# A reordered beginning with seeded PSUM banks, later scatters and a single-step end in a four-layer recurrent kernel

## The chip, the cores and the metric

The kernel runs on one core of one Trainium2 chip. The time is the device time of one execution in microseconds; the profiled execution has a span of its own, from its first to its last instruction.

## What is computed

The input x has 128 sequences of 64 steps with 256 features; cond has 128 rows of 256. Four layers are applied, each added to its input (x = x + layer(x)):

```
L0  z = sigmoid(xz_t + h@U_z + cond@C_z + b_z);  r = sigmoid(xr_t + h@U_r + cond@C_r + b_r)
    hh = tanh(xh_t + (r*h)@U + cond@C + b);      h = (1-z)*h + z*hh        # h starts at 0
L1  xk, xr = x + (x_previous_step - x) * maa_k / maa_r
    slot = expert(token)*512 + running count within the expert; rows over the capacity are dropped
    y = (relu(xk_in_slot @ w_key[e])**2) @ w_value[e], read back by slot;  out = sigmoid(xr@w_recept) * y
L2  h = tanh(h*(1-alpha) + sigmoid(h@Wh + x_t@Wz + b) * x_t)               # h starts at cond
L3  h = tanh(h@Wh + x_t@Wx + b)                                            # h starts at cond
```

There are 16 experts of 512 slots. L0, L2 and L3 are recurrences over the 64 steps.

## The kernel before

Everything lies with features on the 128 partitions, so a step is two halves (K = 2) of 128 columns. Two steps make a pair; NP is 32 pairs. Products with x are made for a pair at once from operands split into a high and a low fp32r part (three products each, `prod_split`, 12 matmuls of 256 columns); products with a recurrent state are fp32 (`prod32`, 8 matmuls of 128 columns in the trace).

**Order.** Each engine has its own program, written out by hand, and runs it in order; semaphores join them. There are three stages.

*Stage A* (pairs 0 to 31, `pair_a` on each engine) is L0. TensorE makes, step by step, the r product (line 358), the z product, four projection matmuls of the next pair, the candidate product (with r*h), the rest of the projections (14 matmuls, line 373), and a transpose of an earlier step's row (line 405). The three gates have two PSUM banks each, one for the pair in work and one for the next. ScalarE takes the sigmoids and the tanh (line 689), splits x (line 628) and copies the row out (`row_out`, line 635). VectorE makes r*h (line 1007), z*hh, the new h (line 1021), and adds the conditioning v2 into the next pair's banks (`add_cond`, line 935); TensorE's r, z and candidate products of a pair wait for that add (`cond_in`). GpSimd adds h to x (line 1243), forms the difference to the step before (line 1246) and scatters the mixed row into its slot in memory (line 1252).

*The beginning* of stage A: the sync queue loads cond, vec, x of pair 0, the three x weights as one 768 KB load, the recurrent weights, more x, and then fills 8 MB of rows with zeros. ScalarE's queue loads the token ids and the three conditioning matrices (line 609). TensorE warms up on zeros (line 384), makes the conditioning products, waits after the first of them for the routing count (`total`, line 399), and then the projections of pair 0. VectorE computes expert ids, the one-hot, one running-count scan (line 883) and its total, splits the weights (`low_matrix`), and adds the conditioning to the banks. The placement into slots (`place`) is spread over the first steps (`spare`). Scatters start when step 3 is done (three at once), one a step from there.

*Stage B* runs the 16 experts, on TensorE alone limited by its matmuls. Before it, and between it and stage C, the gate of L1 (`receptance`) is made for pairs whose L0 output is ready; each needs a delta, a mix (`mix_r`, line 970) and two splits.

*Stage C* runs L1's gating, L2 and L3 pipelined by pairs (`pair_c`, `over_pairs`). It opens with `first_pair`: rows of y are gathered (line 1296) and turned (`turn_y`, line 520), step 0 and 1 of L2 take their input product in fp32 from x directly (`single2`), later pairs by `proj2`. `step2` and `step3` are the recurrent products of L2 and L3, `gate2`/`state2` (lines 807, 813) and `state3` (line 819) their activations, `proj3` the x product of L3. L3 runs about one pair behind L2, so the loop ends with pairs 32 and 33 in which only L3 is left. The last output pair is added by one VectorE op (line 1213) and stored.

## Time and profile before

| | |
|---|---|
| median of 3 runs | 838.95 us (834.97 to 840.86) |
| the profiled execution | 838.04 us, span 836.3 us |
| TensorE busy in the span | 96% |
| VectorE, ScalarE, GpSimd busy | 76%, 53%, 34% |
| mean granted TensorE clock | 0.989 |

Step 1 of stage A begins at 23.2 us of the span, stage A ends near 347, the experts run from 362 to 558, stage C from there to the end. In the rows, a line gives start and duration in us, the engine (PE is TensorE, DVE VectorE, ACT ScalarE, POOL GpSimd), the source line, the operation, output and inputs, and the count of instructions merged in it; in square brackets stands the idle time of the engine before it and what ended that.

### The profile page before, as it was taken

To read this page: it belongs to the slowest core of one execution; us is meant where nothing else is said; L and a number is where in the kernel's file an instruction comes from. 1 tells how busy PE (TensorE), PEld (TensorE's weight loads), DVE (VectorE), ACT (ScalarE), POOL (GpSimd) and SP (SyncE) were. 2 spreads that over 40 slices of the span, in tenths; PEclk is the share of its full clock that TensorE was granted. 3 is DMA by queue.
4 is the path that set the end of the run, shared out by engine and by line. 5 is a ranking of instruction groups with operands and counts; after the bars stand their busy time and mean duration, and the time that the engine had idled before them with its cause. 6 is when DMAs were issued, how large, how long until landed. Compare 5 with 4: busy or idle time off the path is not lost.

```text
span 836.3 us, 19259 instructions
## 1 busy us (share of the span) xinstructions
PE 803.5 (96%) x6448; PEld 777.0 (93%) x6448; DVE 631.7 (76%) x1433; ACT 441.2 (53%) x1037; POOL 287.5 (34%) x302
## 2 busy tenths in 40 slices
PE   8899999999999999689999999997999999999995
PEld 7899999999999999678899889886999999999995
DVE  6877777777777778777668667766988898887773
ACT  3233333333333334357666666753676767676664
POOL 1265555555555555510000000015334353534411
PEclk8999999999999999889999999999999999999999
DMA  9844360000000000046545545312344444445543
GB/s 324 281 126 120 112 244 25 25 25 25 25 25 31 25 25 25 26 139 201 167 143 192 176 149 177 126 56 84 73 106 87 101 91 98 95 93 106 118 81 63
DMA packets 50931, 88.01 MB, mean 105 GB/s; under 512 B 5074, under 2 KB 29785, under 8 KB 50898
## 3 DMA queue, kind: packets, MB, share of 16 engines
q1 hardware_dynamic: 39714, 62.02, 22.4%
q0 software_dynamic: 10608, 24.77, 14.3%
q10 hardware_dynamic: 576, 0.82, 0.3%
q8 instruction: 17, 0.28, 0.1%
q14 instruction: 16, 0.13, 0.1%
HBM read 46.05 MB, written 41.68 MB: 105 GB/s over the span
## 4 chain that ended last, share of the span: by engine, by line
PE 54%; DVE 2%; ACT 1%; issue 1%; DMA 1%; POOL 0%; ACTq 0%; POOLq 0%
PE bank L373 15%; PE bank L358 13%; PE bank L487 11%; PE bank L475 11%; PE bank L464 2%; PE bank L520 2%; DMA yrow<-yrows,slot_i 0%; DVE xrs L912 0%; DMA yrows<-yo 0%; ACT h L819 0%; DVE rr L1121 0%; DVE xr L970 0%; DVE xs L1133 0%; POOL dx L1259 0%; DVE pre L1144 0%
## 5 line engine op out<-in xcount | busy, mean ns | idle before, releaser
L358 PE MATMUL bank<-h,wm 128*128 128x128 f32 x2048 | 250.9, 275 | 4.1 <-ACT h L819 3.3
L358 PEld LDWEIGHTS bank<-h,wm 128*128 128x128 f32 x2048 | 239.0, 192 | 5.6 <-ACT h L819 3.9
L373 PE MATMUL bank<-xsp,wr 128*128 128x256 f32 x1152 | 167.9, 290 | 0.0
L1296 POOL DMA_INDIRECT yrow<-yrows,slot_i x64 | 75.1, 1173 | 228.1 <-DMA yrows<-yo 202.3
L373 PEld LDWEIGHTS bank<-xsp,wr 128*128 128x128 f32 x1152 | 145.4, 190 | 0.0
L1243 POOL TENSOR_TENSOR xs<-xs,h 128x256 f32<-128x256 f32 x63 | 47.0, 747 | 154.7 <-DVE h L1021 154.7
L487 PE MATMUL bank<-wvr,hidr 128*128 128x256 f32 x768 | 95.9, 284 | 0.0
L475 PE MATMUL bank<-einr,wkr 128*128 128x512 f32 x384 | 93.2, 396 | 1.1 <-DVE einr L912 1.1
L487 PEld LDWEIGHTS bank<-wvr,hidr 128*128 128x128 f32 x768 | 93.1, 192 | 0.1
L475 PEld LDWEIGHTS bank<-einr,wkr 128*128 128x128 f32 x384 | 70.0, 188 | 19.5 <-ACT hrel L749 4.5
L1305 POOL DMA_DIRECT2D out<-h x31 | 30.2, 974 | 135.8 <-ACT h L819 124.2
L635 ACT ACTIVATE row<-bank 128x256 f32<-128x256 f32 x64 | 24.5, 383 | 96.4 <-PE bank L405 96.4
L358 PE MATMUL bank<-rg,wm 128*128 128x128 f32 x512 | 68.3, 276 | 4.4 <-DVE rg L1007 4.1
L1252 POOL DMA_INDIRECT rows<-row,slot_i x64 | 67.4, 1053 | 14.3 <-issue 9.6
L358 PEld LDWEIGHTS bank<-rg,wm 128*128 128x128 f32 x512 | 62.5, 191 | 6.1 <-DVE rg L1007 5.2
L935 DVE TENSOR_TENSOR bank<-bank,v 128x512 f32<-128x512 f32 x96 | 63.6, 692 | 4.2 <-PE bank L373 4.2
L1139 DVE TENSOR_TENSOR gz<-g,xs 128x128 f32<-128x128 f32 x128 | 33.4, 290 | 33.7 <-ACT g L807 33.4
L1246 POOL TENSOR_TENSOR dx<-xs 128x256 f32<-128x256 f32 x63 | 55.9, 887 | 4.9
L1007 DVE TENSOR_TENSOR rg<-rg,h 128x128 f32<-128x128 f32 x128 | 34.3, 307 | 25.4 <-ACT rg L689 25.3
L373 PE MATMUL bank<-x3s,wr 128*128 128x256 f32 x384 | 53.1, 287 | 0.0
L373 PE MATMUL bank<-x2s,wr 128*128 128x256 f32 x372 | 51.6, 287 | 1.5 <-DVE x2s L912 1.5
L689 ACT ACTIVATE hh<-bank 128x256 f32<-128x256 f32 x64 | 24.6, 385 | 52.8 <-PE bank L358 52.8
(107 smaller groups left out, 1304.5 us busy)
## 6 DMA issues: line engine op xcount, KB each, us to landing
rows<-zeros SPq DMA_DIRECT2D x4, 2048.0 KB
wkv<-w_key SPq DMA_DIRECT2D x16, 512.0 KB, 4.5
wkv<-w_value SPq DMA_DIRECT2D x16, 512.0 KB, 5.3
ein<-rows SPq DMA_DIRECT2D x16, 512.0 KB, 3.9
out<-xs SPq DMA_DIRECT2D x32, 256.0 KB, 2.8
out<-h POOLq DMA_DIRECT2D x31, 256.0 KB, 4.3
yrows<-yo SPq DMA_DIRECT2D x15, 512.0 KB, 3.5
xs<-x SPq DMA_DIRECT2D x29, 256.0 KB, 2.7
```

Source lines behind the costliest of these rows:

```text
L358: mm = pe.matmul(dst(o), w[:, k, o * P:(o + 1) * P], rhs(k), start=start and o == 0 and k == 0, stop=k == K - 1, skip_group_check=True)
L373: mm = pe.matmul(pair_of(bk)[:, o, :, :], wr[:, m, a, k, o * P:(o + 1) * P], rhs(b, k), start=(o, k, a, b) == (0, 0, HI, HI), stop=False, ...
L475: mm = pe.matmul(HB[f % 2][:, :], wkr[:, u, a, k, f * P:(f + 1) * P], einr[:, b, k, :], start=k == 0 and (a, b) == (HI, HI), stop=k == K - ...
L487: mm = pe.matmul(OB[2 * u + s // 2][:, (s % 2) * D:(s % 2 + 1) * D], hidr[:, a, f, s * P:(s + 1) * P], wvr[:, u, b, f, :], start=f == 0 an ...
L935: dve.tensor_tensor(bk[:, :], bk[:, :], v2[:, g, :, :, :].rearrange("p k s b -> p (k s b)"), ALU.add).then_inc(cond_in[g], 1)
L1007: dve.tensor_tensor(rg[:, k, :], rg[:, k, :], hp[:, half(k)], ALU.mult).then_inc(rh_ready, 1)
L1139: dve.tensor_tensor(gz[:, half(k)], g2[:, half(k)], xs[:, bass.ds(t * W + W + k * B, B)], ALU.mult)\
L1243: pool.tensor_tensor(xs[:, at(t)], xs[:, at(t)], h[:, 1 - u, :], ALU.add).then_inc(x1_ready, 1)
L1246: pool.tensor_tensor(dx[:, u, :], xs[:, at(t - 1)], xs[:, at(t)], ALU.subtract).then_inc(dx_ready, 1)
L1252: pool.indirect_dma_start(rows, bass.IndirectOffsetOnAxis(slot_i[:, t:t + 1], axis=0), row[:, u, :], None, bounds_check=last_slot, oob_is_ ...
L1296: pool.indirect_dma_start(yrow[:, u, :], None, yrows, bass.IndirectOffsetOnAxis(slot_i[:, t:t + 1], axis=0), bounds_check=zero_row, oob_is ...
L1305: pool.dma_start(out[:, bass.ds(n * 2 * W, 2 * W)], h3[:, 2 * q:2 * q + 2, :].rearrange("p s w -> p (s w)"), accum_op=ALU.add).then_inc(su ...
```

## The change

**Loads.** The sync queue brings x of pair 0, the x weights of z, the ids, vec, the x weights of h and of r, x of pair 1, the recurrent weights, and x of pairs 2 to 5; ScalarE's queue brings cond and the conditioning matrices, all in the order z, h, r.

**Beginning.** Nine warming products become four, followed by six products of zeros into the gates' banks. ScalarE writes the conditioning plus bias straight into the banks of pair 0 (`seed_first`) before the projections accumulate on it. Step 0 has no recurrent products: h is z*hh. The sigmoid and tanh of step 0 follow the projections. Pair 1 is projected within step 1 (36 matmuls) and still gets its conditioning by `add_cond`. The count product moves into step 2, the scan is cut in two halves after steps 0 and 1, and `place` moves to steps 3 to 6.

**Seeds.** From pair 2 on, ScalarE copies v2 into each gate's bank (`seed`) in the odd step of the pair that used that bank last: r and z behind the z sigmoid, h behind the row copy. The projections accumulate on it, and TensorE waits for `seeded` and no longer for `cond_in`.

**Scatters.** They begin when step 7 is done, two a step until none is behind (step 13). Rows 4 to 9 have a buffer of their own, `row_more`.

**Last stage.** At its start, step 1's y is turned into another bank, ahead of the first gate's products; VectorE's delta and mix for pair 9 move behind the second inner step, and ScalarE's split behind the second state. At its end, the last pair takes its L3 input product from x directly, in fp32 (`single3`, with L3's x weights loaded once more, 256 KB), `state3` of step 58 comes first on ScalarE, and the last two steps are added and stored one by one.

The core of the diff:

```diff
+SLOTS = 6
+LATE = 10
...
+        FIRST = 6
+        ORDER = (1, 2, 0)
...
-            sp.dma_start(xs[:, 0:W], cond).then_inc(c_in, 16)
-            sp.dma_start(vec[:, :, :], vecs).then_inc(c_in, 16)
             sp.dma_start(xs[:, pair(0)], x[:, 0:2 * W]).then_inc(x0_in, 16)
-            sp.dma_start(wsrc[:, 0:3, :, :], smats[:, 0:3, :, :]).then_inc(ws_in, 16)
+            sp.dma_start(wsrc[:, S_Z, :, :], smats[:, S_Z, :, :]).then_inc(ws_in[S_Z], 16)
+            sp.dma_start(id_i[:, :], ids).then_inc(id_in, 16)
+            sp.dma_start(vec[:, :, :], vecs).then_inc(vec_in, 16)
+            sp.dma_start(wsrc[:, S_H, :, :], smats[:, S_H, :, :]).then_inc(ws_in[S_H], 16)
+            sp.dma_start(wsrc[:, S_R, :, :], smats[:, S_R, :, :]).then_inc(ws_in[S_R], 16)
+            sp.dma_start(xs[:, pair(1)], x[:, 2 * W:4 * W]).then_inc(x1_in, 16)
             sp.dma_start(wm[:, U_R:U_H + 1, :, :], mats[:, U_R:U_H + 1, :, :]).then_inc(um_in, 16)
-            sp.dma_start(xs[:, W + 2 * W:W + FIRST * 2 * W], x[:, 2 * W:FIRST * 2 * W]).then_inc(x_in, 16)
+            sp.dma_start(xs[:, W + 4 * W:W + FIRST * 2 * W], x[:, 4 * W:FIRST * 2 * W]).then_inc(x_in, 16)
...
             load_rows(0, 0)
+            sp.dma_start(wx, smats[:, S_L3, :, :]).then_inc(wx_in, 16)
             sp.dma_start(wz, smats[:, S_L2, :, :]).then_inc(wz_in, 16)
...
+            for t in range(T - 2, T):
+                sp.wait_ge(out_ready, t - (T - 2) + 1)
+                sp.dma_start(out[:, t * W:(t + 1) * W], xs[:, at(t)]).then_inc(last_stored, 16)
...
+                                   start=not seeds and (o, k, a, b) == (0, 0, HI, HI), stop=False, skip_group_check=True)
...
-            keep_warm(9, zeros)
-
-
-            pe.wait_ge(c_in, 32)
-            for g, m in enumerate((C_R, C_Z, C_H)):
-                pe.wait_ge(cm_in[m], 16)
-                prod32(lambda o: gates[g][1][:, half(o)], wc[:, m, :, :], lambda k: xs[:, half(k)], True)\
+            keep_warm(4, zeros)
+            pe.wait_ge(prime_set, 1)
+            for g in ORDER:
+                for part in range(2):
+                    pe.matmul(gates[g][0][:, part * D:(part + 1) * D], zeros_r[:, 0:P], zeros_r[:, :],
+                              start=part == 0, stop=True, skip_group_check=True)
+
+
+            pe.wait_ge(c_in, 16)
+            for g in ORDER:
+                pe.wait_ge(cm_in[g], 16)
+                prod32(lambda o: gates[g][1][:, half(o)], wc[:, g, :, :], lambda k: xs[:, half(k)], True)\
                     .then_inc(v_mm, 1)
-                if g == 0:
-
-                    pe.wait_ge(consts, 4)
-                    pe.wait_ge(total_ready, 1)
-                    pe.matmul(MISC[:, 0:E], lower[:, :], total[:, :], start=True, stop=True).then_inc(before_mm, 1)
+
+            def count_before():
+                pe.wait_ge(consts, 4)
+                pe.wait_ge(total_ready, 1)
+                pe.matmul(MISC[:, 0:E], lower[:, :], total[:, :], start=True, stop=True).then_inc(before_mm, 1)
...
+            def project_x(g, n, q, x, first=0, last=6 * K):
+
+                seeds = not isinstance(n, int) or n != 1
+                if first == 0:
+                    if seeds:
+                        pe.wait_ge(seeded[g], 1 if isinstance(n, int) and n == 0 else n)
+                    else:
+                        pe.wait_ge(v_ready, (1, 2, 3)[g])
+                return prod_split(gates[g][q], (S_R, S_Z, S_H)[g], x, first, last, seeds)
...
                     more = exists(n + 1)
+                    if isinstance(t, int) and t == 0:
+                        continue
+                    start = isinstance(t, int) and t == 1
                     for g, (m, done) in enumerate(((U_R, r_mm), (U_Z, z_mm), (U_H, c_mm))):
-                        if s == 0:
-                            pe.wait_ge(cond_in[g], n + 1)
-                        if g == 2:
+                        if s == 0 and isinstance(n, int) and n == 1:
+                            pe.wait_ge(cond_in[g], 1)
+                        if g == 2 and start:
+                            pe.wait_ge(x_lo, 2)
+                            project_x(0, 1, 1, xn).then_inc(proj_mm[0], 1)
+                        elif g == 2:
+                            if isinstance(t, int) and t == 2:
+                                count_before()
...
+            for i, g in enumerate(ORDER):
+                pe.wait_ge(ws_lo, i + 1)
+                project_x(g, 0, 0, split_of(xsp[:, 0, :, :, :, :])).then_inc(proj_mm[g], 1)
...
+                turn_y(0, 0, 1, 1, bank[3:4])
                 pe.wait_ge(wz_in, 16)
                 single2(0)
                 step2(0, 0, 0)
-                turn_y(0, 0, 1, 1)
...
+            def single3(t, q, s):
+                pe.wait_ge(x3_ready, t + 1)
+                prod32(step_of(Q[q], s), wx, lambda k: xs[:, t * W + W + k * B:t * W + W + (k + 1) * B], start=s == 0)
+
+            def last_pair(t, q):
+                step2(t, q, 0)
+                step3(t - 3, q, 1)
+                proj3(NP - 2, 1 - q)
+                step2(t + 1, q, 1)
+                step3(t - 2, 1 - q, 0)
+                pe.wait_ge(wx_in, 16)
+                single3(t, q, 0)
+                step3(t - 1, 1 - q, 1)
+                single3(t + 1, q, 1)
+                step3(t, q, 0)
+                step3(t + 1, q, 1)
...
-            act.dma_start(id_i[:, :], ids).then_inc(id_in, 16)
-            for m in (C_R, C_Z, C_H):
+            act.dma_start(xs[:, 0:W], cond).then_inc(c_in, 16)
+            for m in ORDER:
                 act.dma_start(wc[:, m, :, :], cmats[:, m, :, :]).then_inc(cm_in[m], 16)
...
+                if isinstance(t, int) and 4 <= t < LATE:
+                    dst = row_more[:, t - 4, :]
+                else:
+                    wait_past(act, scat[u], sent * 16)
+                    dst = row[:, u, :]
+                act.activation(dst, TR[:, 0:D], ACT.Copy).then_inc(row_ready, 1)
...
+            def seed(g, q, t):
+
+                act.wait_ge((r_sig, z_sig, c_tanh)[g], t if g == 0 else t + 1)
+                act.activation(gates[g][q][:, :], v2[:, g, :, :, :].rearrange("p k s b -> p (k s b)"), ACT.Copy)\
+                   .then_inc(seeded[g], 1)
...
+                        if begin and t == 0:
+                            if g == 0:
+                                continue
+                            act.wait_ge(proj_mm[g], 1)
+                        else:
+                            act.wait_ge(mm, t)
...
+                        if g == 1 and s == 1 and exists(n + 2):
+                            seed(0, q, t)
+                            seed(1, q, t)
                     if exists(t - 1, end=T):
                         row_out(t - 1, (2 * q + s - 1) % 4, i - 1 if q == s == 0 else i)
+                    if s == 1 and exists(n + 2):
+                        seed(2, q, t)
+                    if begin and t == 0:
+                        split_x(1, 1)
+                        keep_v(0)
...
+            for g in ORDER:
+                act.wait_ge(ws_in[g], 16)
+                split_matrix(g)
+                act.wait_ge(vec_in, 16)
+                seed_first(g)
...
+            def last_pair(n, q, i):
+                t = 2 * n
+                state3(t - 4, q, 0, i - 1)
+                high_x3(n - 1)
+                gate2(t, q, 0)
+                state2(t, 0)
+                state3(t - 3, q, 1, i - 1)
+                gate2(t + 1, q, 1)
+                state3(t - 2, 1 - q, 0, i)
+                state2(t + 1, 1)
+                state3(t - 1, 1 - q, 1, i)
+                state3(t, q, 0, i)
+                state3(t + 1, q, 1, i)
...
-            high_xr(RA, 0, 1, 2)
             gate2(1, 0, 1, Q)
             state2(1, 1)
+            high_xr(RA, 0, 1, 2)
...
+            low_matrix(ORDER[0])
+            route_ids()
+            low_matrix(ORDER[1])
+            route_ones()
+            low_matrix(ORDER[2])
...
-                if t < 3:
-                    place(t + 1)
+                if t < 2:
+                    running(t)
+                if 3 <= t < 7:
+                    place(t - 3)
...
+                    if isinstance(t, int) and t == 0:
+                        dve.wait_ge(z_sig, 1)
+                        dve.wait_ge(c_tanh, 1)
+                        for k in range(K):
+                            dve.tensor_tensor(hn[:, half(k)], zg[:, k, :], hh[:, k, :], ALU.mult).then_inc(h_ready, 1)
+                        low_x(1, 1)
+                        spare(0)
+                        continue
...
-                    if exists(n + 1):
-                        if s == 0:
-                            add_cond(0, n + 1, 1 - q)
-                        else:
-                            add_cond(1, n + 1, 1 - q)
-                            add_cond(2, n + 1, 1 - q)
+                    if isinstance(t, int) and t == 1:
+                        for g in range(3):
+                            add_cond(g, 1, 1)
+                        low_x(2, 0)
...
-            for s in range(2):
-                first_y(s)
+            first_y(0)
             low_xr(EARLY + 4, 1, 0)
-            ahead_xr(RA - 1)
+            first_y(1)
             inner(0, 0)
             gate_y(1, 1)
             add_y(1)
             add_h2(0, 0)
             low_x2(1)
             inner(1, 1)
+            ahead_xr(RA - 1)
...
-            dve.wait_ge(h3_ready, T + 1)
-            dve.tensor_tensor(xs[:, pair(n)], xs[:, pair(n)], h3[:, 2:4, :].rearrange("p s w -> p (s w)"),
-                              ALU.add).then_inc(out_ready, 1)
+            for t in range(T - 2, T):
+                dve.wait_ge(h3_ready, t + 2)
+                dve.tensor_tensor(xs[:, at(t)], xs[:, at(t)], h3[:, 2 + t % 2, :], ALU.add).then_inc(out_ready, 1)
...
+                    if t == SLOTS + 1:
                         pool.wait_ge(slots_ready, 1)
                         pool.wait_ge(zfill, 16 * (ZPARTS + 1))
-                        scatter(0, 0, 0)
-                        scatter(1, 1, 0)
-                    scatter(t - 1, (2 * q + s - 1) % 4, i - 1 if q == s == 0 else i)
+                    while t > SLOTS and sent[0] < min(t, 2 * (t - SLOTS)):
+                        scatter(sent[0], sent[0] % 4, sent[0] // 4)
+                        sent[0] += 1
```

`running(0)` and `running(1)` are the half scans; the second also makes `total`. `keep_v(g)` writes v2 for gate g, as before, but in steps 0 and 1.

## Rows read from the trace of the kernel before

**Rows 1.** Table of stretches: length, busy time of each engine, clock, DMA share, GB/s

```profile
60.00:335.00 275.00, 274.44 (x2390) 273.08 (x2389) 206.13 (x546) 99.68 (x248) 146.03 (x164) 1.00 0.17 57
```

**Rows 2.** Timeline of an odd step in stage A: TensorE, ScalarE, VectorE

```profile
167.08 1.95 PE L358 MATMUL bank<-h,wm 128*128 128x128 f32 x16
...
172.10 1.17 PE L358 MATMUL bank<-h,wm 128*128 128x128 f32 x9
...
169.06 0.39 ACT L689 ACTIVATE zg<-bank 128x256 f32<-128x256 f32 x1 [0.51 <-PE bank L358]
170.43 0.39 ACT L689 ACTIVATE hh<-bank 128x256 f32<-128x256 f32 x1 [0.98 <-PE bank L358]
...
171.36 0.49 DVE L1021 TENSOR_TENSOR h<-hh,wh 128x128 f32<-128x128 f32 x2
```

**Rows 3.** TensorE's waits: waiting group, releaser, us in total, times, longest

```profile
PE bank L358 <- DVE rg L1007: 4.1, 5, 1.1
```

**Rows 4.** Timeline of TensorE, beginning, and step 5

```profile
1.28 4.19 PE L384 MATMUL bank<-zeros 128*128 128x128 f32 x18 [1.28 <-DVE zeros L861]
5.28 1.08 PE L358 MATMUL bank<-xs,wc 128*128 128x128 f32 x8
9.11 0.58 PE L399 MATMUL bank<-total,lower 128*128 128x16 f32 x2 [2.75 <-DVE total L886]
...
12.94 5.66 PE L373 MATMUL bank<-xsp,wr 128*128 128x256 f32 x36
...
23.23 1.95 PE L358 MATMUL bank<-h,wm 128*128 128x128 f32 x16
...
46.44 1.95 PE L358 MATMUL bank<-h,wm 128*128 128x128 f32 x16
```

**Rows 5.** Timeline at the start of the last stage, TensorE and VectorE

```profile
580.49 1.68 PE L373 MATMUL bank<-xrs_odd,wr 128*128 128x256 f32 x12 [2.01 <-DVE xrs_odd L912]
...
571.28 0.88 DVE L970 SCALAR_TENSOR_TENSOR xr<-dx,vec,xs 128x256 f32<-128x256 f32 x2
```

**Rows 6.** Timeline at the end, TensorE and ScalarE

```profile
820.19 2.05 PE L358 MATMUL bank<-h,wm 128*128 128x128 f32 x16 [1.23 <-ACT h L819]
...
830.07 1.16 PE L358 MATMUL bank<-h,wm 128*128 128x128 f32 x8 [0.78 <-ACT h L819]
...
819.51 0.62 ACT L819 ACTIVATE h<-bank,vec 128x128 f32<-128x128 f32 x2
```

**Rows 7.** Table of stretches, beginning (columns as in rows 1)

```profile
0.00:8.00 8.00, 5.08 (x26) 4.89 (x26) 4.97 (x8) 2.12 (x3) 4.08 (x11) 1.00 0.73 230
8.00:10.00 2.00, 0.89 (x4) 0.92 (x5) 1.77 (x5) 0.37 (x1) 0.00 (x0) 0.68 1.02 420
10.00:15.00 5.00, 5.00 (x25) 5.00 (x25) 3.05 (x4) 4.11 (x10) 0.00 (x0) 0.50 1.03 361
```

**Rows 8.** Timeline of ScalarE, splits of the three x weights

```profile
9.63 1.67 ACT L618 ACTIVATE wr<-wsrc 128x512 fp32r<-128x512 f32 x3 [1.87 <-DMA wsrc<-smats]
```

**Rows 9.** Conditioning matrices' tile: issues, their first and last start, landing

```profile
L609 ACTq DMA_DIRECT2D wc<-cmats x3: 453/453/454, 1.3 to 2.2; - x3
...
DMA to landing us min/median/max: 2.9/5.5/8.1
```

**Rows 10.** Page, groups: count, busy us, mean ns, idle before and releaser

```profile
L1243 POOL TENSOR_TENSOR xs<-xs,h 128x256 f32<-128x256 f32 x63 | 47.0, 747 | 154.7 <-DVE h L1021 154.7
...
L935 DVE TENSOR_TENSOR bank<-bank,v 128x512 f32<-128x512 f32 x96 | 63.6, 692 | 4.2 <-PE bank L373 4.2
```

**Rows 11.** Timeline of VectorE, the running count

```profile
6.46 2.29 DVE L883 TENSOR_TENSOR_SCAN count<-carry,onehot 128x1024 f32<-128x1024 f32 x1
```

**Rows 12.** Timeline of TensorE, end of stage A

```profile
338.34 1.13 PE L358 MATMUL bank<-rg,wm 128*128 128x128 f32 x8 [0.67 <-DVE rg L1007]
```

**Rows 13.** Groups of ScalarE by form (columns as in rows 10)

```profile
L641 ACT ACTIVATE wkr<-wkv 128x1024 fp32r<-128x1024 f32 x16 | 16.9, 1058 | 0.0
L628 ACT ACTIVATE xsp<-xs 128x512 fp32r x24 | 15.0, 626 | 0.0
```

141 lines of the change are left out of this document (76 added, 65 removed).

## The prediction

> **What bounds the kernel now.** I read the table of stretches first. From 60 to 335 us TensorE is busy 274.44 of 275 us [rows 1]: a step of the first recurrence takes 172.10 − 167.08 = 5.02 us and holds nothing but matmuls end to end [rows 2]. So work taken off VectorE there is worth nothing by itself; only the places where TensorE stands can give something. The list of TensorE's waits has few: five for `rg`, 4.1 us together, of which three stand in steps 1 to 3 and two at the end of that stage [rows 3]. The timeline shows where the rest is: the beginning, up to the first matmul of step 1 at 23.23 us [rows 4], the start of the last stage with its wait until 580.49 [rows 5], and the end, where TensorE stands 1.23 us at 820.19 and the chain runs out in lone steps until 830.07 [rows 6]. The expert stage in the middle is not touched.
>
> **The beginning.** Before, the first product with the conditioning runs at 5.28, then TensorE stands 2.75 us until 9.11, for the routing count; the other conditioning products follow, and the 36 projection matmuls take 5.66 from 12.94 on [rows 4]. The change moves the count behind step 1, puts loads in the order of use, seeds banks so that no VectorE add stands between projection and sigmoid, and drops the 24 recurrent matmuls of step 0 (h is zero).
>
> *When data land.* By 8.0 us 1.84 MB have moved (230 GB/s), by 10.0 2.68 MB [rows 7]. ScalarE's queue must bring cond and three matrices (0.90 MB); if the sync queue, whose first 0.9 MB is the same sort of load, shares evenly, that is done by bytes at 7.9. The 0.77 MB weight load had 1.96 MB in it and ahead of it, 8.3 us by bytes, and was first used at 9.63 [rows 8]: 1.3 for landing. So the last conditioning matrix (r) lands near 9.2. The other end: before, the third matrix was issued at 2.2 and landed 8.1 later, at 10.3, with 0.80 MB on that queue [rows 9]; at its pace of 0.256 MB in 3 us, 0.1 MB more gives 11.4. I take 9.2: no 768 KB load now runs beside these four.
>
> *From there.* TensorE does the conditioning matmuls for r last: 8 in 1.08 us, or 8 × 0.233 = 1.9 at the pace of the first 18 (4.19 us) [rows 4]. Then 36 projection matmuls: three times 12 at 1.5 us (the row of 12 shows 1.68 with its tail [rows 5]) is 4.4, or 5.66 as before. Step 1 thus starts at 14.6 at best, at 16.8 with both slow. I take 15.8: the slow pace through r's product and the first third of the splits, since TensorE is busy from 9.2 on. Beside this, VectorE's chain ends at about 12.5 (split of z at 7.5 with its matrix, id chain 1.7, split of h, one-hot 1.2, split of r, 0.7 to 0.9 a split), and the recurrent weights at about 12.1 (1.14 MB still ahead of 1.84, so 10.8 by bytes, and 1.3), so neither sets it.
>
> *The clock.* After the stand of 2.75 us the granted clock was 0.68 on the mean of 8 to 10 us and 0.50 (1.2 GHz) from 10 to 15, with TensorE busy all of these 5 us [rows 4, 7]. The new order has three shorter stands, waiting for z, h and r in turn. The Trainium skill, "TensorE: Matmul & The Clock Gate", Part 1, says that the throttled clock is the default and activity lifts it, and the trace agrees. By that rule alone, with four warming matmul pairs in place of nine and data in drips, conditioning and splits would all run slowly and step 1 would start at 16.8; with the clock kept it would be 14.6.
>
> *Steps 1 to 4.* Step 1 carries 36 projections in place of 18: r and z 1.7 (a row of 16 shows 1.95 with its tail [rows 2]), 12 splits 1.5, candidate 0.9, 24 splits 2.9, transposes 0.2, together 7.2. Step 2 now waits for the count: VectorE does h, three adds of 0.69 [rows 10], one split and the second half scan (2.29 / 2 = 1.15 [rows 11]) before `total`, ending 9.65 after step 1 began, where TensorE would want it at 8.8; with the little matmul, 1.0 lost. Steps 3 and 4 are 5.02 each plus 0.2 for the spread placement. In steps 1 to 3 before, VectorE had adds, a split and a placement between two gates, and TensorE stood for it: 2.3 of the 4.1 for `rg`, since the other two are 1.1 and 0.67 [rows 3, 12]. Each of these steps now loses its one or two adds of 0.69, so I keep 0.2. From step 1 to step 5 that makes 7.2 + 6.0 + 5.02 + 5.2 = 23.4, where before it is 46.44 − 23.23 = 23.21 [rows 4]. Net of the beginning: 23.23 − 15.8 − 0.2 = **7.2 us** (ends 3.9 and 8.4).
>
> *Scatters.* They start after step 7 in place of step 3, two a step. GpSimd waits for h 154.7 us over 63 steps, 2.5 a step, ahead of its xs add [rows 10], and a second scatter of about 1 us fits in that: behind it on the queue stands the next xs add, for which VectorE's h write waits, and it still comes in time. Row 10 on ScalarE waits for scatter 6 once, by some 0.2; its cover is the 0.4 before the next sigmoid. Cost nothing; if that cover is gone, under 1 us once.
>
> **The seeds in the steady state.** The adds of 0.692 us leave VectorE, but for three [rows 10]; 90 copies of 128x512 into PSUM, three a pair, come to ScalarE. No row shows one; nearest is the split from SBUF to SBUF, 0.626 [rows 13], and three such take 1.67 in a row [rows 8], so two take 1.1. In an odd step both stand behind the z sigmoid, and the tanh is queued behind them: z starts at 169.06 and gives way 0.3 later, the tanh starts at 170.43, so 1.08 is free [rows 2]. If they are late, the next are tanh, h at 171.36, and TensorE's next r product, which starts at 172.10, about 0.4 after the first half of h is there [rows 2]. Seed three sits after the row copy and has the same 0.4 to the candidate. I cost all three at nothing, covered by that 1.08 + 0.4. If the cover is gone each pair pays, 30 times.
>
> **End of the first stage.** The 0.67 stand at 338.34 [rows 12] follows two adds (2 × 0.69 less overlap) and a mix on VectorE; without the adds it goes: **0.6** (ends 0 and 0.7, since the chain of residual splits behind it may take it back).
>
> **Start of the last stage.** VectorE did a delta (a 512-column op, 0.68 like the add) and a mix (0.88, until 572.16) ahead of the first inner gate [rows 5]; they now come after the second. The gather that starts it all lands at the same time, but y of step 1 goes to its own bank ahead of the first gate's products. Walking it through from the first turned y at 565.3, with 1.5 for 12 split matmuls and 0.9 for 8 fp32 ones: receptance to 567.0, second turn to 567.3, the first gate's two products to 569.0; sigmoid 0.6, inner 1.1 and tanh 0.3 end at 570.8, while TensorE does the second product, the turns of pair 1 and a receptance until 571.8, so the second gate's product waits for nothing. VectorE adds y of pair 1 until 572.0, ScalarE splits it behind a receptance's sigmoid until 573.1, VectorE until 573.8; then the second inner to 574.8, the moved delta and mix to 576.4, ScalarE's split to 577.0, y of pair 2 to 577.8, add of h to 578.1 and the last split to 578.8. There the receptance that waited until 580.49 starts: **1.6** (ends 0.5 and 2.2: the moved work is now late for this one).
>
> **The end.** The h3 of step 58 was ready to be computed at 818.0 but stood on ScalarE behind a split and a gate, at 819.51, and TensorE stood 1.23 [rows 6]; it now comes first. The last x3 product no longer needs the pair's split: it is an fp32 product of one step (0.9) done while TensorE waited anyway. In the new order step 59's product starts at 818.9 as the gate's ends, x3 of pair 30 at 820.0, the last gate's product at 821.4; steps 60, 61, 62 follow at 822.3, 824.1 and 825.9, each with the 0.9 of a single product ahead of it or the 0.6 of a tanh behind, and the last product starts at 827.5 and not 830.07, and the last add has 256 in place of 512 columns (0.42 for 0.69): **3.0** (ends 2.4 and 3.4). The extra 256 KB weight load goes out far earlier, behind the first rows load; nothing waits on it.
>
> **Sum.** 7.2 + 0.6 + 1.6 + 3.0 = 12.4 off the profiled execution's 838.04 (span 836.3) is 825.6; that execution is 0.9 below the median 838.95, so **826.0**. Ends of the likeliest case: 838.95 − 14.7 = 824 and 838.95 − 6.8 = 832. About 1% (8.4 us, 830.6) is what a measurement can tell from no change.
>
> **Rivals.**
> - *Forecast as summed*, 824 to 829: 0.72.
> - *The beginning is set by the slow end*: r's matrix at 11.4, half clock, step 1 at 11.4 + 1.9 + 5.66 = 19.0. Then the beginning gives 3.9, the sum 9.1, and the time is 830. For it: the landing row [rows 9]. Against: the bytes that move by then. 0.13.
> - *What is reordered does not shorten*: only step 0's 24 matmuls (2.6) and the end (3.0) count, the rest is taken back at the stage borders: 833. Against it speak the waits, which have named releasers. 0.08.
> - *The other side: seeds hold the tanh.* Place: ScalarE in every odd step. If a seed costs what ScalarE's 1024-column copies cost (1.06 us [rows 13]), two are 2.1, late by 1.0, less 0.4 of slack: 0.6 × 30 = 18 and the time is 844. It eats the whole gain from 0.95 us a seed on. 0.05, since the nearest row has 0.626. The Trainium skill, "ScalarE: Activation LUTs", Rules for kernel authors, says to do adds on VectorE and not ScalarE; by that rule this move is the wrong way, but here the rows have ScalarE's copy no dearer than VectorE's add.
> - The small rest, 0.02, is a larger gain.
>
> Faster by over 1%: 0.83, within 1%: 0.12, slower: 0.05.
>
> **What would show it.** First r product of step 1 at 14.6 to 16.8; step 5 near 39; a stand of about 1 us for `total` in step 2; steps of 5.02 with tanh no later than 1.4 after z; no 0.67 stand at the end of the stage; the stand ahead of the receptance ended 1.6 earlier against the first gather; last product 2.6 earlier against the last gates. I am wrong if odd steps are longer than even ones, or step 1 starts after 18.

## The result, and the profile after

| | before | after |
|---|---|---|
| median, 5 runs each (us) | 838.95 (834.97 to 841.0) | 829.97 (828.8 to 830.88) |
| profiled execution, and its span (us) | 838.04, 836.3 | 829.99, 828.2 |
| predicted, with the ends of the likeliest case | | 826.0 (824 to 832) |

The ratio is 0.9885 with a 95% interval of [0.985, 0.992]: faster by 1.1%, as forecast in direction, but 8 to 9 us instead of 12.4. The two traces tell where each microsecond came and went, since the same work can be found in both.

| place in the traces (TensorE) | before | after | sooner by |
|---|---|---|---|
| first product of step 1 | 23.23 | 15.16 | 8.07 |
| step 5 | 46.44 | 38.92 | 7.52 |
| step 8 | 61.52 | 55.32 | 6.20 |
| first product of the experts | 362.41 | 354.41 | 8.00 |
| first gathered row turned, last stage | 565.29 | 559.32 | 5.97 |
| split x3 product of pair 29 | 815.51 | 808.82 | 6.69 |
| last product | 830.07 | 821.50 | 8.57 |
| end of the span | 836.3 | 828.2 | 8.1 |

The gain does not grow from place to place. It falls in steps 5 to 8, rises 1.8 before the experts and falls 2.0 within them, although nothing of the experts was edited.

TensorE's timeline of the beginning, after (start, duration, engine, line, operation, count; in brackets the idle time before it and its releaser), answers to [rows 4]:

```profile
15.16 1.95 PE L375 MATMUL bank<-h,wm 128*128 128x128 f32 x16
...
22.30 1.95 PE L375 MATMUL bank<-h,wm 128*128 128x128 f32 x16
25.06 0.37 PE L421 MATMUL bank<-total,lower 128*128 128x16 f32 x2 [0.81 <-DVE total L1008]
...
33.61 1.95 PE L375 MATMUL bank<-h,wm 128*128 128x128 f32 x16
...
38.92 1.95 PE L375 MATMUL bank<-h,wm 128*128 128x128 f32 x16
...
41.75 1.16 PE L375 MATMUL bank<-rg,wm 128*128 128x128 f32 x8 [0.41 <-DVE rg L1134]
...
44.62 1.95 PE L375 MATMUL bank<-h,wm 128*128 128x128 f32 x16
...
49.64 1.95 PE L375 MATMUL bank<-h,wm 128*128 128x128 f32 x16
...
52.45 1.16 PE L375 MATMUL bank<-rg,wm 128*128 128x128 f32 x8 [0.39 <-DVE rg L1134]
...
55.32 1.95 PE L375 MATMUL bank<-h,wm 128*128 128x128 f32 x16
...
60.34 1.95 PE L375 MATMUL bank<-h,wm 128*128 128x128 f32 x16
```

Take the distances between the step starts. Steps 4, 5 and 7 take 5.31, 5.70 and 5.68 us in place of the 5.02 of an undisturbed step, such as the last one here. VectorE's timeline in steps 4 and 5 names the cause:

```profile
33.48 1.77 DVE L1017 TENSOR_TENSOR count<-count,before 128x1024 f32<-128x1024 f32 x1
35.64 0.55 DVE L1134 TENSOR_TENSOR rg<-rg,h 128x128 f32<-128x128 f32 x2 [0.39 <-DVE count L1017]
...
39.19 1.76 DVE L1020 TENSOR_TENSOR count<-count,onehot 128x1024 f32<-128x1024 f32 x1
40.99 0.91 DVE L1134 TENSOR_TENSOR rg<-rg,h 128x128 f32<-128x128 f32 x2
```

The reset product `rg` of the next step is queued behind the placing operation of 1.8 us, and TensorE waits for `rg`. In step 5 `rg` starts right behind it and itself takes 0.91 in place of 0.49; in step 4 another 0.39 pass that this queue does not explain. In step 7 the last placing operations, 2.2 us together, stand ahead of `rg` in the same way.

At the border to the experts, TensorE's timeline after shows receptances behind waits, and then the first expert:

```profile
345.28 2.93 PE L390 MATMUL bank<-xrs,wr 128*128 128x256 f32 x12 [1.74 <-DVE xrs L1034]
350.36 1.69 PE L390 MATMUL bank<-xrs,wr 128*128 128x256 f32 x12 [2.15 <-DVE xrs L1034]
351.88 1.87 PE L503 MATMUL bank<-ident,ein 128*128 128x128 f32 x8
354.41 7.76 PE L514 MATMUL bank<-einr,wkr 128*128 128x512 f32 x24 [0.65 <-DVE einr L1034]
```

Twelve equal products take 2.93 us and then 1.69, and 24 expert products take 7.76. Before, it was the receptances alone that took long, and the 24 products took 5.70:

```profile
347.18 2.91 PE L373 MATMUL bank<-xrs,wr 128*128 128x256 f32 x12
...
352.35 2.05 PE L373 MATMUL bank<-xrs,wr 128*128 128x256 f32 x12 [2.00 <-DVE xrs L912]
357.42 2.93 PE L373 MATMUL bank<-xrs,wr 128*128 128x256 f32 x12 [3.02 <-DVE xrs L912]
...
362.41 5.70 PE L475 MATMUL bank<-einr,wkr 128*128 128x512 f32 x24 [1.15 <-DVE einr L912]
```

The table of stretches gives the reason (stretch, length, TensorE's busy time and count, granted clock, DMA share, GB/s); first after, then before:

```profile
352.00:355.00 3.00, 2.35 (x11) 0.50 0.07 27
355.00:358.00 3.00, 3.00 (x9) 0.50 0.89 312
```

```profile
354.00:357.00 3.00, 0.40 (x2) 0.50 0.27 94
357.00:360.00 3.00, 2.58 (x12) 0.50 0.48 174
```

A granted clock of 0.50 is the lower of the two levels, 1.2 GHz. In both kernels it fell after TensorE had stood there. Before, slow stretches covered waits and receptances (the one at 347.18 too, with 0.50 from 348 to 350). After, they covered one receptance (0.50 from 346 to 348) and the first expert, with TensorE busy all the time.

### The profile page after: what moved, and what is told of

Read it like the earlier page. It is cut to its first block, busy times and chain, and to the rows that moved or that the text cites. A ratio compares the mean times of both kernels' runs of the same rounds, so it can differ in the third digit from the quotient of the medians.

```text
span 828.2 us, 19280 instructions
## 1 busy us (share of the span) xinstructions
PE 801.7 (97%) x6424; PEld 774.6 (94%) x6424; DVE 569.9 (69%) x1338; ACT 485.2 (59%) x1131; POOL 287.5 (35%) x302
## 4 chain that ended last, share of the span: by engine, by line
PE 55%; DMA 1%; DVE 1%; ACT 1%; issue 1%; POOL 0%; ACTq 0%; POOLq 0%
PE bank L390 15%; PE bank L375 14%; PE bank L514 11%; PE bank L526 11%; PE bank L559 2%; PE bank L503 2%; DMA yrow<-yrows,slot_i 1%; DMA yrows<-yo 0%; DVE xrs L1034 0%; ACT h L912 0%; ACT xrs L721 0%; DVE xr L1087 0%; DVE x2s L1034 0%; DVE x3s L1034 0%; DVE einr L1034 0%
## 5 line engine op out<-in xcount | busy, mean ns | idle before, releaser
L1427 POOL DMA_INDIRECT yrow<-yrows,slot_i x64 | 71.2, 1112 | 228.3 <-DMA yrows<-yo 203.4
L1374 POOL TENSOR_TENSOR xs<-xs,h 128x256 f32<-128x256 f32 x63 | 58.4, 927 | 144.1 <-DVE h L1148 133.9
L514 PE MATMUL bank<-einr,wkr 128*128 128x512 f32 x384 | 95.2, 402 | 0.7 <-DVE einr L1034 0.7
L701 ACT ACTIVATE row<-bank 128x256 f32<-128x256 f32 x58 | 22.2, 383 | 88.1 <-PE bank L427 88.1
L1383 POOL DMA_INDIRECT rows<-row,slot_i x58 | 61.1, 1053 | 12.7 <-issue 9.0
L900 ACT ACTIVATE g<-bank,vec 128x128 f32<-128x128 f32 x128 | 40.0, 364 | 23.2 <-PE bank L375 22.9
L833 ACT ACTIVATE hidr<-hsq 128x512 fp32r<-128x512 f32 x64 | 40.2, 628 | 19.7 <-DVE hsq L1203 19.7
L751 ACT ACTIVATE bank<-v 128x512 f32<-128x512 f32 x90 | 51.4, 597 | 0.0
```

Of the source, the lines that this page charges most:

```text
L514: mm = pe.matmul(HB[f % 2][:, :], wkr[:, u, a, k, f * P:(f + 1) * P], einr[:, b, k, :], start=k == 0 and (a, b) == (HI, HI), stop=k == K - ...
L751: act.activation(gates[g][q][:, :], v2[:, g, :, :, :].rearrange("p k s b -> p (k s b)"), ACT.Copy)\
L833: act.activation(hidr[:, HI, f, :], hsq[:, f % 2, :], ACT.Copy).then_inc(hid_hi, 1)
L900: act.activation(g2[:, half(k)], pair_of(banks[q])[:, k, s, :], ACT.Sigmoid, bias=vec[:, V_B2, k:k + 1]).then_inc(g_sig, 1)
L1374: pool.tensor_tensor(xs[:, at(t)], xs[:, at(t)], h[:, 1 - u, :], ALU.add).then_inc(x1_ready, 1)
L1383: pool.indirect_dma_start(rows, bass.IndirectOffsetOnAxis(slot_i[:, t:t + 1], axis=0), row_more[:, t - 4, :] if 4 <= t < LATE else row[:, ...
```

## Theory and rivals

The theory has three parts. **Placing**: the moved routing operations cost 1.3 us in steps 5 to 8 and 0.3 before. **Clock**: the gain and loss around the experts, and most of what is missing at the start of the last stage, is work that happened to run at 1.2 GHz. **End**: something behind the last product takes back 0.5 us. The rivals: VectorE's and GpSimd's interference for the first, a late load or split for the second, the order of the last stage's beginning being worth little whatever the clock, and the two small stores at the end.

## Experiments

The kernel after ran in the first session only. In the three later ones the kernel before had medians of 840.97, 842.76 and 841.57 us in place of 838.95. So a median that stands 2 us from 829.97 shows little by itself, and what an edit is worth is read from the traces.

**Filling the waits before the experts.** Products of the identity by itself, whose results nobody reads, stand in the waits:

```diff
+                    if isinstance(t, int) and t == T - 1:
+                        keep_warm(7, ident, 4)
...
             for n in range(2, EARLY):
+                keep_warm((7, 9)[n - 2], ident, 4)
                 receptance(n, 0, MISC, 1)
             turn_in(0, 0, 0)
+            keep_warm(2, ident, 4)
```

> The kernel after, with products of the identity by itself put into TensorE's waits between stage A and the experts (27 products of 128x128, some 0.22 us each by the sixteen-instruction products of a step, 1.95 us). Clock theory: the first 24 products of expert 1 took 7.76 us after and the same work 5.70 us before because the granted clock stood at 0.50 there after the waits of 1.74 and 2.15 us before two receptances, and not for any wait; with the waits filled the 24 products take 5.7 again and the span falls by about 2 us, to some 826 (time 828). Rival, a late load or split of the first expert's rows or weights: the products' first start stays and they still take 7.8, no gain; the added work may then cost up to 0.5. In both cases the steps of stage A and all of the last stage stay as they are.

Measured: 825.76 us (824.24 to 828.93), ratio to before 0.9834 [0.9793, 0.9875]; span 823.7. The timeline and stretches of this kernel:

```profile
349.84 1.68 PE L390 MATMUL bank<-xrs,wr 128*128 128x256 f32 x12 [1.39 <-DVE xrs L1039]
351.36 1.04 PE L506 MATMUL bank<-ident,ein 128*128 128x128 f32 x8
352.23 0.61 PE L401 MATMUL bank<-ident 128*128 128x128 f32 x4
353.57 5.74 PE L517 MATMUL bank<-einr,wkr 128*128 128x512 f32 x24 [0.73 <-DVE einr L1039]
```

```profile
352.00:355.00 3.00, 2.27 (x14) 1.00 0.36 93
355.00:358.00 3.00, 3.00 (x14) 1.00 1.04 401
```

The clock stays at 1.00, the same 24 products take 5.74 us, and they still start 0.73 behind `einr`. No load was late; the clock it was. The median stands 4.2 below the kernel after, and 3.9 below the fourth experiment, which ran in the same session and differs from the kernel after in its last store only. That is more than the 2 expected; in this profile the last stage was also free of slow stretches, which the edit doesn't reach.

**Filling the waits before the last stage.**

```diff
+                keep_warm(2, ident, 1)
                 receptance(EARLY + 2, 0, REC[0], 2)
+                keep_warm(8, ident, 1)
                 pe.wait_ge(o_ready, E * 2)
```

> The kernel after, with ten such products put into the two waits ahead of the last stage (0.63 us before the receptance of pair 6, 1.93 us for the first gathered rows). Clock theory: after that wait the twelve products of the next receptance took 2.40 us and the eight of the first step's input product 1.74, where they took 1.66 and 1.05 before; with the wait filled they take 1.66 and 1.05 again, and about 1.4 us of the predicted 1.6 comes back, so the steady part of the last stage starts 0.8 to 1.4 us sooner. Rival, the chain of VectorE and ScalarE through the first gates is what sets it: those products are faster but the receptance that ends the beginning of the stage still starts at the same distance from the first gather (18.2 us), gain 0 to 0.3.

Measured: 828.92 us (827.58 to 829.82), ratio 0.9867 [0.9828, 0.9906]. First after, then with the wait filled:

```profile
559.49 2.40 PE L390 MATMUL bank<-xrs_odd,wr 128*128 128x256 f32 x12
...
562.11 1.74 PE L375 MATMUL bank<-xs,wm 128*128 128x128 f32 x8
...
574.24 1.68 PE L390 MATMUL bank<-xrs_odd,wr 128*128 128x256 f32 x12 [2.21 <-DVE xrs_odd L1034]
```

```profile
558.85 1.61 PE L390 MATMUL bank<-xrs_odd,wr 128*128 128x256 f32 x12
...
560.52 1.06 PE L375 MATMUL bank<-xs,wm 128*128 128x128 f32 x8
...
571.88 2.58 PE L390 MATMUL bank<-xrs_odd,wr 128*128 128x256 f32 x12 [2.15 <-DVE xrs_odd L1036]
```

Half right. The products behind the filled wait run in 1.61 and 1.06, and the receptance that ends the beginning starts 13.2 us after the first gathered row in place of 14.9 (my "18.2" in the expectation was a slip). But that receptance stands behind a wait of 2.15 us which was left unfilled, and now it ran slowly itself (2.58). Whether the filling moved a slow stretch there is not shown: the next experiment fills nothing, and its profile has the same two values (1.61 behind the open wait, then 2.89).

**Cutting the placing finer.**

```diff
-                if 3 <= t < 7:
-                    place(t - 3)
+                if 2 <= t < 8:
+                    place(t - 2)      # copy | add | 5/8 multiply | rest, half sum | half sum | last four
```

> The kernel after, with the placing of the rows cut finer and moved to where VectorE idles: the copy and a third of the last part after step 2, the add after 3, five eighths of the multiply after 4, the rest and half of the sum over experts after 5, the other half after 6, the last four after 7. Theory of the placing: the stalls of 0.29, 0.68 and 0.66 us in steps 4, 5 and 7 come from the 1.8 to 2.2 us of placing ahead of the next step's reset product on VectorE; with pieces that fit the idle 1.22 us of an even and 1.82 of an odd step they go, step 9 starts 1.3 to 1.6 us sooner than 60.34 and the time falls by as much. Rival, GpSimd's and VectorE's interference (VectorE's operations take longer while GpSimd works): the pieces are slowed as well, and half or more of the 1.6 stays.

Measured: from step 1 to step 9 it takes 44.19 us (14.49 to 58.68) in place of 45.18, so 0.99 of the 1.6 came back. The median, 829.88 us (826.10 to 830.44), shows nothing of it, because single executions differ by 4 us. Steps 4 and 5 keep 0.35 and 0.27. VectorE's row in step 4, and GpSimd's beside it:

```profile
34.55 1.04 DVE L1144 TENSOR_TENSOR rg<-rg,h 128x128 f32<-128x128 f32 x2 [0.71 <-ACT rg L767]
```

```profile
32.78 1.64 POOL L1384 TENSOR_TENSOR xs<-xs,h 128x256 f32<-128x256 f32 x1 [3.11 <-DVE h L1158]
34.50 0.74 POOL L1387 TENSOR_TENSOR dx<-xs 128x256 f32<-128x256 f32 x1
```

Here `rg` waited for its own sigmoid and was still late: it took 1.04 instead of 0.49 beside GpSimd's `dx`, which in turn was late since GpSimd's add had taken 1.64 beside VectorE's add of 1024 columns (in quiet steps GpSimd's add takes 0.73). So three fifths of the loss were queueing. By these rows the rest is interference, the rival, in step 4; in step 5 `rg` was still queued behind the 640-column multiply, which took 1.35 us beside GpSimd where the add of 1024 columns took 1.22. No run takes GpSimd's work away, so this part is argued. The Trainium skill, "GPSIMD Engine Reference", Specifications, says that GpSimd shares its SBUF interfaces with VectorE and contends with VectorE's instructions of two SBUF inputs; these are such, and the rows agree.

**One store in place of two at the end.**

```diff
-            for t in range(T - 2, T):
-                sp.wait_ge(out_ready, t - (T - 2) + 1)
-                sp.dma_start(out[:, t * W:(t + 1) * W], xs[:, at(t)]).then_inc(last_stored, 16)
+            sp.wait_ge(out_ready, 2)
+            sp.dma_start(out[:, (NP - 1) * 2 * W:NP * 2 * W], xs[:, pair(NP - 1)]).then_inc(last_stored, 16)
```

> The kernel after, with the last two steps' results sent as one store behind the second addition, as before, in place of two. After, the span ends 4.8 us behind the start of the last addition (823.41 to 828.2), before 4.3 (831.98 to 836.3), though its addition is 0.27 shorter. Theory that the second store, sent while the first and GpSimd's last accumulating store are under way, ends later: with one store the end comes 0.5 to 0.8 us sooner. Rival, the accumulating store of the pair before or a fixed tail sets the end: no change within 0.2.

Measured: 829.67 us (827.61 to 831.04); from the last product to the end of the span 6.66 us, after 6.70. The two stores are not it.

**The old order of the last stage's beginning.**

```diff
-                turn_y(0, 0, 1, 1, bank[3:4])
                 pe.wait_ge(wz_in, 16)
                 single2(0)
                 step2(0, 0, 0)
+                turn_y(0, 0, 1, 1)
```

with VectorE's and ScalarE's order put back likewise.

> The kernel after, with the order of the last stage's beginning put back (second step's rows turned behind the first state product, into the first bank; the split for pair 8 and the ahead mix behind both first gates). The gain of this part as it stands between the first gather and the steady pairs is 0.28 us at the receptance of pair 9 and 0.7 by the twelfth pair, where 1.6 was predicted. If the order is worth 1.6 and the half clock took 1.3 of it, the old order with no dip of the clock would cost nothing to 0.7 us, with a dip of its own 1.5 to 2; if the order is worth only 0.3 to 0.7 whatever the clock, the time rises by 0.3 to 0.7.

Measured: 832.26 us (828.03 to 833.56), 2.3 above the kernel after, but in another session. In its profile the turned rows of pairs 2 and 3 come 13.72 us behind the first gathered row, after 11.68; both have a slow stretch in it (and this kernel a second one behind it). Without one the old order takes 12.16 (before) and the new 10.04 (first experiment). So the order is worth 2.0 to 2.1 either way, and a slow stretch costs 1.6 either way. Setting the kernel before, which had none here, beside the kernel after, which had one, left 0.5 of it in sight.

**The old end.** The last pair run by pairs, one addition, one store:

```diff
-                if isinstance(n, int) and n >= NP - 1:
-                    if n == NP - 1:
-                        last_pair(2 * n, q)
-                    return
```

> The kernel after, with the last pair run by pairs as before (split products, one addition, one store). The prediction put 3.0 us on this part; the traces show the last product 1.9 us sooner against the work before it, and 1.4 by the end of the span. So it should be 1.4 us slower by the traces, 3.0 by the prediction. Rival, that the end is set by stores whatever the products do: within 0.3.

Measured: 831.63 us (831.17 to 832.72), 1.7 above the kernel after. By the profile, from the x3 product of pair 29 to the last product it takes 14.83 in place of 12.68, and from there to the end 6.10 in place of 6.70: 1.55. By the profiles the end is worth about half of the 3.0.

**The kernel before, with its waits filled.** The edits of the first two experiments in the kernel before.

> The kernel before, with the same filling of TensorE's waits ahead of the experts and ahead of the last stage. Clock theory: before, the granted clock was 0.50 at 355 to 360 us and only the last receptance (2.93 us in place of 1.7) ran in it, the experts did not; so filling gives 1.0 to 1.5 us there, nothing at the last stage (clock 1.00 there before), and the time falls by 1 to 1.5. If filled waits gave 2 us or more here too, the loss at the experts' start would not be the change's accident.

Measured: 834.98 us (834.54 to 837.24), ratio to before 0.9916 [0.9898, 0.9934], where the kernel before had 842.76 in the same session. That is 7 to 8 us, far more than the 1 to 1.5 that one profile let me expect. The spans of the two profiles differ by 3.2 only, and 1.4 of that stand at the very beginning (step 1 at 21.86 in place of 23.23, where [rows 7] had the clock at 0.50), which filling doesn't touch. The profiled execution of before took 838.04, and its runs in these three sessions 833.67 to 843.82. The mean granted clock of each run goes with these times: the kernel before took 833.67 to 834.07 us in the four runs at 0.997, and 838.0 to 843.82 in the 28 others, all at 0.989 or below. Filled, it ran at 0.993 to 0.997. By these figures the longer runs lost their time to the lower level; where in the kernel, no profile here shows. And the four best unfilled runs are 0.5 to 0.9 faster than the best filled one, so filling itself may cost up to that.

**All together.** Both fillings and the finer placing.

> The kernel after with the waits filled at both places and the finer placing. If the three losses are apart and all real: 2.0 + 1.3 + 1.4 us below the kernel after, some 825 us. If the place in time of the clock's fall decides, the finer placing alone moves it, and the sum of the parts is not reached, or passed; with the waits filled no work should run at half clock, so that the sum holds.

Measured: 825.94 us (824.58 to 826.83), ratio 0.98 [0.9781, 0.982]; expected 825. The receptance of pair 9, behind the wait that is still open, was slow here (2.93 us), as in the best version below, and not slow with both waits filled and nothing else (1.68). Filling that wait too was not tried.

**A third copy in the odd steps.** The seeds' own price can't be seen where it is zero, so one more is put in front of the tanh:

```diff
+                if g == 1 and not (isinstance(n, int) and n < 4):
+                    wait_past(act, extra, n - 4)
+                    act.activation(MISC[:, :], src, ACT.Copy).then_inc(extra, 1)
                 act.activation(gates[g][q][:, :], src, ACT.Copy).then_inc(seeded[g], 1)
```

> The kernel after, with one more copy of 128x512 into an unused bank on ScalarE ahead of the second seed, in 26 of the odd steps (about 0.6 us each). The prediction cost the seeds at nothing, with 1.08 us free ahead of the tanh and 0.4 of slack behind it; two seeds took 1.11, so about 0.4 is left. By that the third copy makes every such odd step 0.15 to 0.25 us longer, 4 to 6 us in all, and the even steps stay at 5.02. Rival, that there is far more slack than the prediction's, since VectorE now idles some 1.2 us a step: no change. Other rival, that there is none: 0.55 a pair, 14 us.

Measured: 833.91 us (831.84 to 834.69), 3.9 above. ScalarE and TensorE in this kernel:

```profile
174.55 0.38 ACT L772 ACTIVATE zg<-bank 128x256 f32<-128x256 f32 x1 [0.51 <-PE bank L375]
174.83 0.60 ACT L757 ACTIVATE bank<-v 128x512 f32<-128x512 f32 x1
175.35 0.59 ACT L756 ACTIVATE bank<-v 128x512 f32<-128x512 f32 x1
175.87 0.59 ACT L757 ACTIVATE bank<-v 128x512 f32<-128x512 f32 x1
176.39 0.37 ACT L772 ACTIVATE hh<-bank 128x256 f32<-128x256 f32 x1
```

```profile
162.36 1.95 PE L375 MATMUL bank<-h,wm 128*128 128x128 f32 x16
167.45 2.05 PE L375 MATMUL bank<-h,wm 128*128 128x128 f32 x16
172.57 1.95 PE L375 MATMUL bank<-h,wm 128*128 128x128 f32 x16
177.66 2.05 PE L375 MATMUL bank<-h,wm 128*128 128x128 f32 x16
```

From step 8 to the last steps of the stage this kernel falls back 3.95 us (55.15 and 311.47, after 55.32 and 307.69): 0.16 for each of 25 copies of 0.52. The slack was 0.36, as close as the 0.4 of the prediction. The two seeds fit into the free time with 0.36 us left and cost nothing.

**The last accumulating store replaced.** VectorE adds the h3 of pair 30, which then leaves by a plain store:

```diff
-            store_x3(NP - 2, 0, NP // 2 - 1)
+            sp.wait_ge(out_ready, 2)
+            sp.dma_start(out[:, (NP - 2) * 2 * W:(NP - 1) * 2 * W], xs[:, pair(NP - 2)]).then_inc(last_stored, 16)
...
-            for t in range(T - 2, T):
+            for t in range(T - 4, T):
                 dve.wait_ge(h3_ready, t + 2)
...
-                if exists(n - 2, end=NP - 1):
+                if exists(n - 2, end=NP - 2):
                     add_h3(n - 2, q, i - 1)
```

> The kernel after, with the h3 of the last pair but one (pair 30) added by VectorE and sent by a plain store, in place of a store of x3 and GpSimd's accumulating store. In all nine profiles so far the span ends 8.3 to 8.5 us behind the issue of that last accumulating store, in the new end as in the old, while the distance from the last plain store's addition is 3.5 to 3.7 in the old end and 4.3 to 4.5 in the new. Theory: the accumulating store sets the end, and the new end sends it only 8.2 us sooner where the products ran out 8.6 sooner. Without it the span ends 3.5 to 3.7 behind the last addition's end, so 0.7 to 0.9 us sooner against the last product (tail 5.8 to 6.0 in place of 6.7). Rival, the two last plain stores or a fixed tail: 6.5 to 6.8 stays.

Measured: 827.93 us (825.47 to 828.67), ratio 0.984 [0.9815, 0.9865]. GpSimd's last accumulating store, TensorE's last product and VectorE's last addition, after (span 828.2) and here (span 826.2):

```profile
819.80 0.86 POOL L1436 DMA_DIRECT2D out<-h  x1 [3.53 <-ACT h L912]
...
821.50 1.16 PE L375 MATMUL bank<-h,wm 128*128 128x128 f32 x8 [0.78 <-ACT h L912]
...
823.41 0.42 DVE L1345 TENSOR_TENSOR xs<-xs,h 128x256 f32<-128x256 f32 x1 [1.51 <-ACT h L912]
```

```profile
815.52 0.86 POOL L1437 DMA_DIRECT2D out<-h  x1 [5.36 <-ACT h L913]
```

```profile
821.60 1.16 PE L376 MATMUL bank<-h,wm 128*128 128x128 f32 x8 [0.78 <-ACT h L913]
```

```profile
823.51 0.42 DVE L1346 TENSOR_TENSOR xs<-xs,h 128x256 f32<-128x256 f32 x1 [1.51 <-ACT h L913]
```

The products end at the same time, and the tail behind the last one goes from 6.70 to 4.60. I expected 5.8, from plain stores 3.5 behind the addition; in fact they need 2.3. By the distances the accumulating store set the end of the old order too: it is 8.3 to 8.6 us from its issue to the end of the span in each kernel that has it. In the kernel before, the last addition ends 3.6 us before the end of the span, where 2.3 would do for a plain store.

**The kernel after, both waits filled.** The first two edits, nothing else.

> The kernel after with the waits ahead of the experts and ahead of the last stage both filled, nothing else. Against the kernel before with the same filling (834.98 us) it tells what the change is worth where no matmul behind these waits falls to half clock. By the parts of the two traces without such a fall: beginning and first steps 5.3, end of stage A and experts 0.3, beginning of the last stage 2.4, end 1.9 less 0.5: 9.4, so 825.6 us. If the clock's falls only spread the times and cost both kernels the same, the gain is the 8 to 9 us of the unfilled pair.

Measured: 826.14 us (824.57 to 826.44), span 824.4. Against the filled kernel before (834.98, span 833.1, another session) that is 8.8 us, and 8.7 in the spans. Neither trace has a slow stretch at the two borders, so this pair comes nearest to what the change itself is worth; the beginning of both still has slow products.

**The best version.** Both fillings, the finer placing and the replaced store.

> The kernel after with both waits filled, the placing cut finer and the last accumulating store replaced. If the accumulating store sets the end, 0.7 to 0.9 us below the same without its replacement (825.94), some 825; if not, 826.

Measured: 823.62 us (822.11 to 825.28), ratio to before 0.9794 [0.9769, 0.9819]; 2.5 below both fillings alone in the same session, and 6.3 below the kernel after and 2.3 below the same without the replaced store in others.

## Why the prediction was right in direction and too large

Each term of the sum, against the two profiles and against the pair with filled waits:

| term | predicted | before to after | filled pair |
|---|---|---|---|
| beginning, up to step 5 | 7.2 | 7.52 | 6.64 |
| steps 5 to 8 | 0 | −1.32 | −1.24 |
| seeds, end of the first stage | 0.6 | 1.80 | 0.06 |
| experts | 0 | −2.03 | 0.05 |
| last stage up to x3 of pair 29 | 1.6 | 0.72 | 1.93 |
| the end, up to the last product | 2.6 | 1.88 | 1.83 |
| behind it | 0.4 | −0.47 | −0.57 |
| sum | 12.4 | 8.1 | 8.7 |

The time of 829.97 lies inside the ends of 824 and 832, but above the 824 to 829 that was given 0.72.

- **The beginning** came to the time that was forecast, and only in part by the forecast way: step 1 at 15.16 (forecast 15.8), 0.81 for `total` (1.0), step 5 at 38.92 ("near 39"), 23.76 from step 1 to 5 (23.4). The landing of r's matrix at 9.2, from which the sum starts, set nothing: the three conditioning matrices were issued by 2.2 us and landed at most 6.2 later, and TensorE waited for none but the first. What set it was TensorE's own pace:

```profile
6.26 4.97 PE L375 MATMUL bank<-xs,wc 128*128 128x128 f32 x24 [1.63 <-DMA wc<-cmats]
10.99 4.33 PE L390 MATMUL bank<-xsp,wr 128*128 128x256 f32 x36
```

The 24 conditioning products took 0.21 us each, near the 16 of before at a granted clock of 0.50 (3.76, 0.235 each) and far from the first 8 there (1.08). The 36 projections then ran as the fast end had them. The sum had them start at 11.1, behind a late matrix, and they started at 10.99, behind slow products: that nearness is luck.

- **The placement** is the step that failed, at the point where the sum ended. I closed it at step 5 with 0.2 for the placement, though the diff places until step 6 and so delays steps up to 7; each of these operations is as long as VectorE's free time or longer, 1.2 us in an even step and 1.8 in an odd one. It cost 1.3 us more.
- **The clock at the beginning**: the granted clock reads 1.00 in every stretch from 0 to 20 us after, but the pace of the conditioning products is that of the lower level until about 10 us; the column reads 1.00 over the first 18 products of before too, which took 0.233 each. So the slow pace through r's product came true, the slow third of the splits did not. The baseline had luck of its own: the filled kernel before started step 1 at 21.86 and not at 23.23, so some of the 7.5 belongs to the one execution that I summed against.
- **Seeds**: right. 90 copies of 597 ns on the mean, steps of 5.02, no difference of odd and even. The rule against this move (the Trainium skill, "ScalarE: Activation LUTs", Rules for kernel authors: adds belong on VectorE) did not decide here: VectorE's add took 692 [rows 10], and with the seed the matmuls' accumulation does the adding.
- **End of the first stage**: the lower end of 0 to 0.7 was the right one. The stand of [rows 12] shrank from 0.67 to 0.15, but the waits for `rg`, `xk` and the residual splits behind it stayed (1.15, 1.64, 1.74), and step 8 to the experts takes 298.8 in the filled kernel before and 298.7 in the filled kernel after. The 1.8 seen there and the 2.0 lost right behind are slow stretches, which fell on receptances in one kernel and on one receptance and the first expert in the other. No term had this.
- **The last stage's beginning**: right in mechanism and size (1.6; 1.9 without slow stretches), but 0.7 in the two profiles, since 1.6 of it went into a slow stretch that only the second one had.
- **The end**: mis-sized twice. The order came as walked through, x3 of pair 30 where I had it, but a lone step takes 1.94 us from product to product (819.56 to 821.50) where I let the last have 1.6; half of the 0.7 by which the last product missed is that, the rest gathered in the steps ahead. And I let the last addition and its store set the end; GpSimd's accumulating store did, and it came 8.2 sooner, less than the products. The term itself was written too high: its 2.57 for the last product and 0.27 for the shorter addition make 2.8, not 3.0.
- **Scatters**: right, two per step beside steps of 5.02.
- **The rivals**: "a slow beginning" gave 830, the time that was measured, for a reason that was not at work: step 1 started at 15.16 and not at its 19.0.

The Trainium skill, "TensorE: Matmul & The Clock Gate", Part 1, says of the slow ramp of a kernel that how many matmuls run slowly in it varies from run to run of one kernel, and puts its penalty under 1% of a typical span. What the fillings took away here are falls in mid-kernel, and they are of that size: 0.9% in the kernel before and 0.5% after, by the medians with and without fillings (the latter from two sessions). But 1% is also the size of this change.

## What to carry to other kernels

Before a gain of 1% is credited to an edit, lay the two traces side by side place by place and look at the granted clock behind each wait of TensorE; filling those waits with idle products in both versions shows what the edit itself does. Close a sum only behind the last instruction that was moved, and hold each moved one against the free time of the step where it lands. At the end of a kernel ask which store completes last, not which is issued last.

## What was not expected of the hardware

- After stands of about 2 us the granted clock fell at different places in different executions, though the program up to there is the same in six of these kernels. In the eight profiles with open waits before the experts (after and seven experiments), their first 24 products took 7.49 to 7.76 us in five and 5.71 to 5.73 in three; in those three only receptances ran slowly (2.67 to 2.93 in place of 1.68). Among the six with the same program it was five and one. With the waits filled it was 5.72 to 5.74 in all five.
- An accumulating store of 256 KB from GpSimd's queue held the end of the span for 8.3 to 8.6 us from its issue; plain stores let it end 2.3 us behind the addition that feeds them.
- VectorE's and GpSimd's operations took longer where they met: 0.49 to 1.04 us for the `rg` pair of VectorE, 0.73 to 1.64 for GpSimd's add.
- The column of the granted clock reads 1.00 over the first products of both kernels, while their pace (0.21 to 0.233 us a product) is that of the lower level.
